# Split parts stored once and loaded with repeats, projections in dimension-major order, preparation one group earlier

### What does this kernel compute?

```python
# x: (16, 512, 128), 16 heads of 8
# decayed attention: k and v through a latent of 32
scores = clip(einsum("bhqd,bhkd->bhqk", q, k_rec) / sqrt(128), -1e4, 1e4) * exp(-1e-4 * abs(i - j))
out = softmax(scores) @ v_rec @ Wo
x = x + layernorm(out)
# causal attention and experts, on layernorm(x)
q, k = q * cos + rotate_half(q) * sin, k * cos + rotate_half(k) * sin
h = x + softmax(where(causal, -inf, q @ k.T * 8 ** -0.5)) @ v @ wo
y = h + moe(rmsnorm(h))          # 8 experts, hidden 384, top 2
```

### What does the change do?

Each of the three parts of a tensor is now stored once, in one transfer, and the repeats are made by the loads: a stack is loaded by six transfers (two halves of heads, three runs of terms), of which those of the queries read one part several times and those of the keys read three, two and one parts. The projection weights are reordered on their columns from head-major to (odd or even, dimension, pair of heads), so a dimension of eight heads is one contiguous 8 KB row in DRAM and one partition of a stack. `far` gets a second buffer and is loaded whole, once a body. `residual` gets its own tile instead of `x_in`. Norm, transpose, projections and splits move to earlier units: all splits now lie in group 1. The stacks of the next sequence are loaded after the first half of the body, and the result is stored by ScalarE's queue at the body's end.

```diff
-Q_RUNS = [(0, 3, 0), (3, 5, 0), (5, 6, 0)]
-K_RUNS = [(0, 3, 0), (3, 5, 1), (5, 6, 2)]
+Q_RUNS = [(0, 3, 0), (3, 5, 1), (5, 6, 2)]
+K_RUNS = [(0, 3, 0), (3, 5, 0), (5, 6, 0)]
...
 STACKS = {DECAYED: [Q_UP, Q_DOWN, K_DOWN, K_UP], CAUSAL: [Q_UP, K_DOWN]}
-SPLIT_AT = {DECAYED: [(1, 6), (1, 9), (2, 2), (2, 6)], CAUSAL: [(1, 12), (2, 7)]}
+SPLIT_AT = {DECAYED: [(1, 0), (1, 3), (1, 6), (1, 9)], CAUSAL: [(1, 4), (1, 8)]}
...
 MAX_TURN_AT = {DECAYED: 7, CAUSAL: 6}
-TURN_AT = {DECAYED: (0, 15), CAUSAL: (1, 1)}
-QUERIES_AT = {DECAYED: (1, 3), CAUSAL: (1, 4)}
-NEAR_LOADS = 4
-FAR_LOADS = 4
+TURN_AT = {DECAYED: (0, 12), CAUSAL: (0, 13)}
+QUERIES_AT = {DECAYED: (0, 14), CAUSAL: (0, 15)}
+STACK_LOADS = 2 * len(Q_RUNS)
+KEYS_AT = {DECAYED: (1, 1), CAUSAL: (1, 3)}
...
-        far = sb("far", [P, 2, PAIRS, SEQ], BF16)
+        far = [sb(f"far{i}", [P, 2, PAIRS, SEQ], BF16) for i in range(2)]
...
-        residual = x_in
+        residual = sb("residual", [P, QT, D])
...
-        wq_rot = sb("wq_rot", [P, HEADS, HD])
-        wk_rot = sb("wk_rot", [P, HEADS, HD])
+        wq_rot = sb("wq_rot", [P, 2, HD, PAIRS])
+        wk_rot = sb("wk_rot", [P, 2, HD, PAIRS])
...
         CONSTS = [(ident, t["ident"]), (g1, t["g1"].rearrange("(d a) -> d a", a=1)),
-                  (wq[DECAYED], t["Wq"]), (wo[DECAYED], t["Wo"]),
-                  (wq[CAUSAL], t["wq"]), (wk[CAUSAL], t["wk"]), (wv[CAUSAL], t["wv"]),
+                  (wq[DECAYED], t["Wq_by_dim"]), (wo[DECAYED], t["Wo"]),
+                  (wq[CAUSAL], t["wq_by_dim"]), (wk[CAUSAL], t["wk_by_dim"]), (wv[CAUSAL], t["wv"]),
...
             def store_parts(p, kind, par, i):
-
                 wait_apart(sp, sp_passed, part2_ready, tensors_before(p, kind) + i + 1)
-                k = STACKS[kind][i]
-                dst = t["scratch"][par, k].rearrange("h d n s -> (h d) n s")
-                for first, end, part in Q_RUNS if k in (Q_UP, Q_DOWN) else K_RUNS:
-                    n = end - first
-                    src = parts[:, i, 0:n, :] if k in (Q_UP, Q_DOWN) else \
-                        parts[:, i, part:part + 1, :].to_broadcast([P, n, SEQ])
-                    sp.dma_start(dst[:, first:end, :], src).then_inc(parts_stored, 16)
-
-            def load_stack(par, k, p0, p1, signal):
-                src = t["scratch"][par, k].rearrange("(c e) d n s -> e (d n) c s", e=2)
+                sp.dma_start(t["scratch"][par, STACKS[kind][i]].rearrange("n r s -> r n s"), parts[:, i, :, :])\
+                  .then_inc(parts_stored, 16)
+
+            def load_stack(par, k, signal):
+
+
                 for odd in range(2):
-                    sp.dma_start(stacked(par, k, odd, TERM_ROWS)[:, p0:p1, :], src[odd, :, p0:p1, :])\
-                      .then_inc(signal, 16)
-
-            def load_near(p, kind, par):
-                wait_apart(sp, sp_passed, parts_stored, 48 * (tensors_before(p, kind) + len(STACKS[kind])))
-                wait_apart(sp, sp_passed, b_scored, 64 * (p - 1))
-                load_stack(par, Q_UP, 0, PAIRS, near_loaded)
-                load_stack(par, K_DOWN, 0, PAIRS, near_loaded)
-
-            def load_far(b, g, par):
-                wait_apart(sp, sp_passed, b_scored, 64 * (b - 1) + UNITS * (g + 1))
-                wait_apart(sp, sp_passed, far_loaded, 16 * FAR_LOADS * (GROUPS * b + g))
-                load_stack(par, Q_DOWN, 2 * g, 2 * g + 2, far_loaded)
-                load_stack(par, K_UP, 2 * g, 2 * g + 2, far_loaded)
+                    src = t["scratch"][par, k, :, HALF * odd:HALF * (odd + 1), :].rearrange("n (d c) s -> n d c s", d=HD)
+                    for first, end, part in Q_RUNS if k in (Q_UP, Q_DOWN) else K_RUNS:
+                        n = end - first
+                        read = src[part:part + 1].to_broadcast([n, HD, PAIRS, SEQ]) if k in (Q_UP, Q_DOWN) else src[0:n]
+                        sp.dma_start(stacked(par, k, odd, TERM_ROWS)[HD * first:HD * end, :, :], read).then_inc(signal, 16)
...
             def body(b, par, ka, kp, kn):
                 p, q = b + 1, b - 1
                 if kn:
                     wait_apart(sp, sp_passed, xn_ready, p)
-                    wait_apart(sp, sp_passed, y_ready, b - 1)
...
-                if ka == DECAYED:
-                    load_far(b, 1, par)
                 if kn == CAUSAL:
...
                 if ka:
                     load_max_rows(scored(b, 1, par, ka, kp))
-                if ka == DECAYED:
-                    load_far(b, 2, par)
+                if kn:
+                    for i in range(len(STACKS[kn])):
+                        store_parts(p, kn, 1 - par, i)
                 if kp:
-                    if kn:
-                        wait_apart(sp, sp_passed, xn_ready, p + 1)
                     wait_apart(sp, sp_passed, y_ready, q)
                     if kp == CAUSAL:
                         wait_apart(sp, sp_passed, ln_stored, 16 * (q - decayed + 1))
                     src = t["x"][q] if kp == DECAYED else t["ln_x1"][q - decayed]
                     sp.dma_start(residual[:, :, :], src.rearrange("(t p) d -> p t d", p=P))\
                       .then_inc(residual_loaded, 16)
-                n = len(STACKS[kn]) if kn else 0
-                for i in range(n // 2):
-                    store_parts(p, kn, 1 - par, i)
+                if kn:
+                    wait_apart(sp, sp_passed, b_scored, 64 * b)
+                    wait_apart(sp, sp_passed, parts_stored, 16 * (tensors_before(p, kn) + len(STACKS[kn])))
+                    load_stack(1 - par, Q_UP, near_loaded)
+                    load_stack(1 - par, K_DOWN, near_loaded)
                 if ka:
                     load_max_rows(scored(b, 2, par, ka, kp))
-                for i in range(n // 2, n):
-                    store_parts(p, kn, 1 - par, i)
-                if ka == DECAYED:
-                    load_far(b, 3, par)
-                if kn:
-                    load_near(p, kn, 1 - par)
+                if kn == DECAYED:
+                    load_stack(1 - par, Q_DOWN, far_loaded)
+                    load_stack(1 - par, K_UP, far_loaded)
                 if ka:
                     load_max_rows(scored(b, 3, par, ka, kp))
-                if kn == DECAYED:
-                    load_far(p, 0, 1 - par)
-                if kp:
-                    wait_apart(sp, sp_passed, y_ready, q + 1)
-                    dst = t["x1"][q] if kp == DECAYED else t["h"][q - decayed]
-                    sp.dma_start(dst.rearrange("(t p) d -> p t d", p=P), y[:, :, :]).then_inc(y_stored, 16)
...
                 if g == 0 and u == 0:
-                    pe.wait_ge(near_loaded, 16 * NEAR_LOADS * (b + 1))
+                    pe.wait_ge(near_loaded, 16 * 2 * STACK_LOADS * (b + 1))
...
-                    if kind == DECAYED:
-                        pe.wait_ge(far_loaded, 16 * FAR_LOADS * (GROUPS * b + g + 1))
+                    if kind == DECAYED and g == 0:
+                        pe.wait_ge(far_loaded, 16 * 2 * STACK_LOADS * (b + 1))
...
-                        if (g, u) == (1, 8) and kn == CAUSAL:
+                        if (g, u) == (1, 1) and kn == CAUSAL:
                             take_bank(qrot_taken, p - decayed + 1)
-                            nc.tensor.matmul(bank[:, :], wq_rot[:, :, :].rearrange("p h d -> p (h d)"), x_t[:, :],
+                            nc.tensor.matmul(bank[:, :], wq_rot[:, :, :, :].rearrange("p e d c -> p (e d c)"), x_t[:, :],
...
-                        if (g, u) == (1, 14) and kn:
+                        if (g, u) == KEYS_AT.get(kn):
...
-                        if (g, u) == (2, 2) and kn == CAUSAL:
+                        if (g, u) == (1, 5) and kn == CAUSAL:
                             take_bank(krot_taken, p - decayed + 1)
-                            nc.tensor.matmul(bank[:, :], wk_rot[:, :, :].rearrange("p h d -> p (h d)"), x_t[:, :],
+                            nc.tensor.matmul(bank[:, :], wk_rot[:, :, :, :].rearrange("p e d c -> p (e d c)"), x_t[:, :],
...
+            def store_result(q, kind):
+                act.wait_ge(y_ready, q + 1)
+                dst = t["x1"][q] if kind == DECAYED else t["h"][q - decayed]
+                act.dma_start(dst.rearrange("(t p) d -> p t d", p=P), y[:, :, :]).then_inc(y_stored, 16)
+
...
                                 if (g, u) == (sg, su):
                                     act.wait_ge(scaled_ready, n + 1)
 
-                                    wait(act, parts_stored, 48 * tensors_before(p, kn))
+                                    if i == 0:
+                                        wait(act, parts_stored, 16 * tensors_before(p, kn))
...
+                if kp:
+                    store_result(q, kp)
...
             for rot, w in ((wq_rot, wq[CAUSAL]), (wk_rot, wk[CAUSAL])):
-                w3 = w[:, :].rearrange("p (h d) -> p h d", d=HD)
-                nc.vector.tensor_scalar(rot[:, :, 0:half], w3[:, :, half:HD], -1.0, None, ALU.mult)
-                last = nc.vector.tensor_copy(rot[:, :, half:HD], w3[:, :, 0:half])
```

(51 more changed lines are left out.)

### What does the profiler show before the change?

One profiled execution on the slowest core, in us unless ns is written; L12 is line 12 of the kernel. 1 busy time (PEld: TensorE's weight loads), 2 busy tenths in 40 slices (PEclk: granted clock), 3 DMA queues, 4 the chain that ended last, 5 costly groups with the idle time before them and its releaser, 6 DMA issues. The chain is left out here.

```text
span 2813.4 us, 60471 instructions
## 1 busy us (share of the span) xinstructions
PE 2047.8 (73%) x15467; PEld 897.6 (32%) x15467; DVE 1814.8 (65%) x6236; ACT 1537.5 (55%) x2969; POOL 1231.5 (44%) x2050
## 2 busy tenths in 40 slices
PE   3888888888888888888878788888871111499960
PEld 1233222223323333322222222232221111488850
DVE  3787778787778787666667666666633333466656
ACT  1687777777777776755556555555551111244423
POOL 1354445454445444433334333333323555355556
PEclk9999999999999999977789778888875555699985
DMA  4344434443344444332233322333205000332224
GB/s 115 96 104 106 110 105 126 102 108 105 104 105 104 105 121 98 79 80 62 65 71 90 79 62 65 70 88 76 63 17 173 31 31 29 95 113 94 72 71 143
DMA packets 246413, 248.53 MB, mean 88 GB/s; under 512 B 21750, under 2 KB 216136, under 8 KB 245896
## 3 DMA queue, kind: packets, MB, share of 16 engines
q1 hardware_dynamic: 236968, 225.80, 31.9%
q0 software_dynamic: 9088, 18.89, 2.0%
HBM read 130.95 MB, written 115.20 MB: 87 GB/s over the span
## 5 line engine op out<-in xcount | busy, mean ns | idle before, releaser
L615 ACT ACTIVATE probs<-score_b 128x640 f32<-128x640 f32 (+4 forms) x2048 | 1113.2, 568 | 663.6 <-PE score_b L470 380.2
L742 DVE CUSTOM_DVE_ANT_0 junk<-score_a,decay 128x512 bf16<-128x512 f32 x1024 | 683.5, 686 | 235.2 <-PE score_a L447 217.9
L447 PE MATMUL score_a<-near 48*128 48x512 bf16 (+3 forms) x1552 | 569.1, 379 | 234.9 <-DVE maxima L742 162.7
L488 PE MATMUL heads_sum<-probs,values 128*9 128x256 f32 (+3 forms) x6144 | 567.3, 475 | 0.1
L447 PEld LDWEIGHTS score_a<-near 48*128 48x128 bf16 x1552 | 146.2, 95 | 801.8 <-DVE maxima L742 563.6
L742 DVE CUSTOM_DVE_ANT_0 junk<-score_a,causal 128x128 bf16<-128x128 f32 (+3 forms) x528 | 252.5, 488 | 211.0 <-PE score_a L447 187.0
L470 PE MATMUL score_b<-near 51*128 51x512 bf16 (+3 forms) x1024 | 315.3, 351 | 83.1 <-ACT probs L615 79.8
L868 POOL TENSOR_SCALAR_AFFINE_SELECT probs<-probs 128x512 f32<-128x512 f32 x256 | 163.2, 637 | 444.5 <-ACT probs L615 444.3
L861 POOL TENSOR_SCALAR_AFFINE_SELECT probs<-probs 128x512 f32<-128x512 f32 x256 | 175.6, 686 | 375.1 <-ACT probs L615 375.0
L464 PE MATMUL score_b<-near 51*128 51x128 bf16 (+3 forms) x1024 | 307.5, 309 | 2.9 <-ACT probs L615 1.4
L466 PE MATMUL score_b<-far 51*128 51x512 bf16 (+3 forms) x1024 | 296.3, 304 | 0.0
(11 more groups left out here) (200 smaller groups left out, 3154.3 us busy)
## 6 DMA issues: line engine op xcount, KB each, us to landing
near<-split_terms SPq DMA_DIRECT2D x128, 384.0 KB, 8.1
split_terms<-parts SPq DMA_DIRECT2D x96, 384.0 KB, 3.1
split_terms<-parts SPq DMA_DIRECT2D x96, 256.0 KB, 3.1
far<-split_terms SPq DMA_DIRECT2D x256, 96.0 KB, 2.5
split_terms<-parts SPq DMA_DIRECT2D x96, 128.0 KB, 3.4
rows<-gathered_rows SPq DMA_DIRECT2D x39, 264.0 KB, 2.7
x_in<-in_x SPq DMA_DIRECT2D x32, 256.0 KB, 3.3
rows<-returned_rows SPq DMA_DIRECT2D x32, 256.0 KB, 3.4
```

What stands on the lines that cost most here:

```text
L447: nc.tensor.matmul(ps[:, 0:keys], head_rows(par, Q_UP, h, TERM_ROWS)[:, P * qt:P * (qt + 1)], head_rows(par, K_DOWN, h, TERM_ROWS)[:, 0:ke ...
L488: last = nc.tensor.matmul(heads_sum[32 * j:32 * j + HD + 1, first:end], values[par][:, kt, HEADS_PER_GROUP * g + j, :], probs[:, slot, at: ...
L615: nc.scalar.activation(probs[:, u, 0:wide], score_b[u % 2][:, first:first + wide], ACT.Exp).then_inc(b_exped, 1)
L742: nc.vector.tensor_tensor_reduce(out=junk[:, u % 4, 0:keys], in0=ps[:, 0:keys], in1=table, scale=1.0, scalar=NEG, op0=op, op1=ALU.max, acc ...
```

### How long did it take before?

| what | before |
|---|---|
| median of the timed runs | 2804.13 us |
| the profiled execution's own time | 2815.17 us |
| span of its trace | 2813.4 us |
| TensorE busy (PE) | 2047.8 us, 73% |
| VectorE busy (DVE) | 1814.8 us, 65% |
| ScalarE busy (ACT) | 1537.5 us, 55% |
| GpSimd busy (POOL) | 1231.5 us, 44% |
| mean DMA traffic | 88 GB/s, 248.53 MB |

### What did the forecast say?

The prediction took TensorE at a low clock to bound the causal half, with little to win in the decayed half. 60% of about 190 us, 115 us with the 36 us wait included, gave 2690 us, 2615 to 2770 in 8 of 10 cases.

### Did it help?

Run time went up by 25.7%.

The changed kernel took 3522.94 us (median of four runs, 3516.45 to 3547.9), the kernel before 2805.13 us in the same comparison: a ratio of 1.2567, 95% interval 1.2498 to 1.2636. It is 718 us slower.

What follows compares the result with a forecast made beforehand.

Steps and rivals of the forecast that it cites:

- The change takes the wait away: Causal half: the first score's wait for its stacks, 36.2 us in 13 times, 2.8 us each, lies on the path and goes.
- Loads stay as many bytes, in longer rows: Stack loads: as many bytes as before, in longer rows, started a good 20 us before they are needed.
- half as many bytes are stored: Stores of the stacks' parts: 1.5 instead of 3 MB for a decayed batch.
- The clock, 115 us to be won: Causal half: slow-stretch matmuls at the fast pace, 13 us a batch, about 190 us in 15; 60% taken, wait included.
- the prediction's own reserve: Causal half: projections two units apart can stall TensorE on VectorE, ScalarE and GpSimd, keeping the clock down in some batches.
- The decayed half stays: Decayed half: clock 0.97, TensorE 83% busy, little to win; a few us saved by far loads and lost to result stores.
- The other side, near 2860 us: Packed projections and maxima behind twelve loads stall TensorE about 4 us in 32 batches; loss some 90 us; slower: 0.09.

### Why was the prediction wrong?

**The main cause.** 2690 us was forecast and 3522.94 us measured. The loads of the stacks were put ahead of the row maxima and of the next input in the same queue, and they are slow. One decayed body's loads took 42 us at 74 GB/s, and TensorE waited 466.6 us in all for 6 KB transfers behind them. With the maxima alone sent through another queue, 5.0 us of these waits were left, so it was the order in the queue that made them. Moving nothing but the place of the loads, behind the maxima and the input, took the kernel from 3522.94 to 3147.79 us. With one transfer for each term as well, so that the work is spread over more DMA engines, it took 3029.86 us. The two together are 493 of the 718 us lost.

**"The change takes the wait away."** The change was to have the stacks in place before the first causal score needs them. Right by itself: that wait, 2.8 us a body, went. But its sum looked only at whether the stacks would come in time, 20 us ahead of their use, and not at what would stand behind them.

**"Loads stay as many bytes, in longer rows."** Here the first step failed: the loads were forecast to be no slower than before. I took rows of 8 KB to be at least as fast as rows of 1 KB. Before, near stacks came at 177 GB/s on nearly all engines (a share of 0.92). After, most transfers had an outer dimension of 3 or 2, and at the end of a body's loads the share was that of two engines of sixteen (0.13), at 55 GB/s; with an outer dimension of 8 it was 0.51, with 48 it was 0.97. That half as many bytes are stored was true; what it is worth no run shows by itself.

**The clock, 115 us to be won.** This step failed as well, and it was the largest term of the sum (13 us in 15 bodies is 195, not the 190 it started from, which changes little). I took the wait for the stacks to be what brings the clock down in a causal body, since the slow stretch begins with it. With the preparation alone (norm, transpose, projections and splits) moved to its earlier units, in the kernel before, that wait was gone in every causal body, and the granted clock over the causal half was 0.79 where it had been 0.82; a causal body took 60.6 us where it had been 58.8. The kernel before had a body without the wait, too, and over its first 32 us the clock was 0.63, against 0.57 in the body that the prediction read. An order in time was read as a cause. What does keep the clock down is not shown. Nor do the runs show that it is the prediction's own reserve, stalls on the packed projections: in one body with the preparation moved, a stretch with three of the projections and their waits ran at 1.00, and the clock was 0.50 behind them, while TensorE was 97% busy.

**"The decayed half stays."** Wrong: its bodies went from 69.1 to 95.0 us. Fourteen of them took 364 us more; 217.3 us of that are waits for maxima, and 116 us are TensorE's own longer time (805.6 to 921.5 us) at a clock of 0.83 for 0.97. The preparation packed into groups 0 and 1 costs a decayed body 5.4 us alone, at a clock of 0.92. In all the kernel before with the new preparation alone takes 2927.93 us against 2801.40, 127 us more. A half that runs at 0.97 has that much to lose, and the prediction priced mostly what could be won.

**The other side, near 2860 us.** As the strongest way to a slower kernel the prediction named the right mechanism, row maxima queued behind twelve loads and packed projections, but priced it at 4 us a body. The waits for maxima alone were about 15 us a body (231.9 us in 16 decayed and 234.7 us in 15 causal ones), nearly four times as much, and the clock fell with them. The 4 us were an estimate without a row behind it. The sum was wrong as well: 4 us in 32 bodies less the 36 us saved is a loss of 92 us, which gives 2896 us and not 2860. A chance of 0.09 was too small for a mechanism that needed only a transfer in front of another.

**What stays open.** With both repairs the kernel is still 102 us above the preparation alone. 105.9 us of waits for near stacks are seen there, 20.8 us with the preparation alone (each with 20 to 26 us for the very first stacks); a place or a form of the loads without them has no run. The dimension-major order and the single store have no runs by themselves either, nor has any single part of the moved preparation, so what brings the decayed clock down to 0.92 stays open.

### What carries over to other kernels?

Before moving a long load forward, list what stands behind it in the same queue and by when that is needed; here 6 KB that TensorE needed 4 us after they were issued stood behind 1.5 MB that nothing needed before the next body. Look at the outer dimension of both sides of a transfer, not only at the length of its rows, and check by the busy share of the DMA engines how many of them it uses. And take a low clock for the effect of a wait only when a run without that wait shows a higher one.

### What did the runs show of the hardware that I had not expected?

More busy engines did not bring as much more speed. With rows of 8 KB into the 48 partitions of a stack's half, a busy share of two engines moved 55 GB/s (27 each), of eight 82 GB/s at first (10 each) and 189 GB/s at the end of the same loads (24 each), of nearly all sixteen 150 to 205 GB/s. So the share tells how many engines are busy and not how fast they move. Before, nearly all sixteen reached 177 GB/s with rows of 1 KB, so the eightfold row was worth little. The Trainium skill, page "SBUF — State Buffer", section "Door 1: The DMA port swizzle", says that partitions 0 to 63 reach only eight of sixteen ports, some 218 GB/s at most, and that four neighbouring partitions share a port. By it the eight rows of one term reach two ports, by an estimate 54 GB/s for one such transfer alone; with several in flight, in both halves of the partitions, 82 and 205 GB/s neither bear that out nor refute it, and no run here isolates it.

Issuing can slow down, too: behind the twelve near loads the twelve far ones, of the same sizes, took SyncE 14.4 us to issue, where the near ones took 7.6 us and the far ones, with their place moved away from them, 7.5 us. It is not the backlog alone: with one transfer a term, 24 far loads behind 24 near ones took 8.6 us against 8.1. What makes the difference no run shows.
